# The last context key of the cross attention: from a scaled add on VectorE to a fifth matmul on TensorE

## The chip, the cores and the metric

The kernel runs as one program on 1 core of one Trainium2 chip. The metric is the device time of an execution in microseconds. Of a program on several cores it would be that of the slowest; here there is only one.

## The reference, cut to what matters

The input x has 32 sequences of 32 tokens with 128 features; a context of 257 rows of 128 features belongs to each sequence. Two layers follow: cross attention, RWKV mixing and a mixture of 8 experts, then a post-norm block with self attention, cross attention and a dense MLP, a helical attention, and a mixture of 16 experts. The two cross attentions are what the change is about:

```python
def _L0_xattn_ref(x, w1, w2):            # called with w1 = w2 = ctx_1024, [32, 257, 128]
    h = jnp.einsum('eth,efh->etf', x, w1)
    g = jax.nn.gelu(h, approximate=True)
    out = jnp.einsum('etf,efh->eth', g, w2)
    return out
...
def attention(Q, K, V, causal):          # in L1: attention(y, Z, Z, causal=False), Z = ctx_1024
    scores = jnp.einsum('bqd,bkd->bqk', Q, K) / jnp.sqrt(jnp.asarray(d_k, Q.dtype))
    ...
    w = jax.nn.softmax(scores, axis=-1)
    return jnp.einsum('bqk,bkd->bqd', w, V)
...
x = x + _L0_xattn_ref(_layernorm(x, axis=-1), ctx_1024, ctx_1024)
x = x + _L0_attn_ref(_layernorm(x, axis=-1), ...)
```

257 is two blocks of 128 keys and one key more. That last key is handled by itself.

## The kernel before

The 1024 tokens lie on 128 partitions as NT = 8 tiles; a tile holds SPT = 4 sequences of T = 32 tokens. Each engine has its own program, written out by hand in the order in which it runs, and the engines meet at semaphores. Nothing reorders the work.

`cross(call)` is one cross attention, over the 8 tiles. Call 0 is the first stage of the kernel (with GELU for the softmax), call 1 lies in the second layer. For a tile t:

- **scores(t)** on TensorE (L333): four matmuls, one for each sequence, 32 rows each, against 257 keys, into `bank[2 + u % 2]`.
- ScalarE turns them into weights `cprobs(t)` (L792 GELU in call 0, L881 exp in call 1), and increments `c_probs`. In call 1 VectorE has first found the row maximum (`top(t)`, L1157 and L1158, semaphore `c_max`).
- **turn_probs(t)** on TensorE (L344): two 128x128 transposes of the first 256 keys' weights into `bank[4 + u % 2]`; `c_ptr`.
- VectorE copies the transposed weights to SBUF (`cpT(t)`, L1189); `c_pT`.
- **weigh(t)** on TensorE (L355): eight matmuls, of 32 output rows each, weights times context rows; `c_out`.
- **result(t)** on VectorE (L1174 in call 0, L1176 in call 1): adds it to the running sum; `c_x`. In call 1 it scales by the reciprocal of the softmax sum (L1164).

The 257th key goes another way. `spread_keys()` (L498 to L506) runs once at the start: TensorE turns the 0/1 table `seq4` (which token belongs to which sequence of its tile), ScalarE copies it (L782), two matmuls with `zlast` (the last context row of each sequence, 4 x 8 x 128) lay that row out for every token, and ScalarE copies the two halves to `zkey` (L787). `last_key(t)` on VectorE (L1167) then adds `zkey` times the weight of the 257th key to the sum before `result(t)` does; in call 1 it first multiplies the weight by the reciprocal sum (`pkey`, L1165).

TensorE goes through a call as scores(0), scores(1), and then for each t: turn_probs(t), scores(t + 2), weigh(t - 1). VectorE goes for each t through last_key(t), the copy cpT(t), result(t - 2), and in call 1 top(t + 2).

SyncE issues all loads at the start in this order: x, the constants, zlast, then zT and z of each tile (`z_loaded[t]`), then the parameters. GpSimd waits for the parameters and then increments `const_ready` (L1020), on which TensorE waits after cross(0).

Of the kernel before, what the change touches and what calls it, by code (L numbers as in the profile page):

```python
# [21 lines left out]
ALU = mybir.AluOpType  # L22
# [3 lines left out]
P = 128  # L26
# [3 lines left out]
HN = HT * P  # L30
# [36 lines left out]
def build(nc, d):  # L67
    with ExitStack() as ctx:
# [42 lines left out]
        zkey = sb("zkey", [P, NT, D])  # L111
        pkey = sb("pkey", [P, NT])
# [46 lines left out]
        cprobs = lambda t: work[:, t * 260:t * 260 + S]  # L159
        cpT = lambda t: work[:, 2200 + t * 256:2200 + (t + 1) * 256]  # L160
        zlast, seqT = work[0:SPT, 5000:5000 + NT * D], work[0:SPT, 6100:6100 + P]
# [50 lines left out]
        def parts_of(w):  # L212
# [13 lines left out]
        c_scores, c_max, c_probs, c_key, c_ptr, c_pT, c_out, c_x = (  # L226
            sem("c_" + n) for n in ("scores", "max", "probs", "key", "ptr", "pT", "out", "x"))
        k_turned, k_seq, k_spread, k_key = (sem("k_" + n) for n in ("turned", "seq", "spread", "key"))
# [43 lines left out]
        def _(sp):  # L272
# [3 lines left out]
            sp.dma_start(zlast[:, :], d["zlast"].rearrange("s t h -> s (t h)")).then_inc(zl_loaded, 16)  # L276
# [26 lines left out]
        def _(pe):  # L303
# [20 lines left out]
            def cross(call):  # L324

                def scores(t):
                    u = NT * call + t
                    pe.wait_ge(z_loaded[t], 32)
                    if u >= 2:
                        pe.wait_ge(c_probs, u - 1)  # L330
                    for j in range(SPT):
                        b = SPT * t + j
                        last = pe.matmul(bank[2 + u % 2][T * j:T * j + T, 0:S], YT[:, b * T:(b + 1) * T], zT[:, b, :],  # L333
                                         start=True, stop=True)
                    last.then_inc(c_scores, 1)

                def turn_probs(t):
                    u = NT * call + t
                    pe.wait_ge(c_probs, u + 1)
                    if u >= 2:  # L340
                        pe.wait_ge(c_pT, u - 1)
                    b = bank[4 + u % 2]
                    for c in range(2):
                        last = pe.transpose(blk(b, c), blk(cprobs(t), c), ident)  # L344
                    last.then_inc(c_ptr, 1)

                def weigh(t):
                    u = NT * call + t
                    pe.wait_ge(c_pT, u + 1)
                    if u >= 2:  # L350
                        pe.wait_ge(c_x, u - 1)
                    o = bank[6 + u % 2]
                    for j in range(SPT):
                        for c in range(2):
                            last = pe.matmul(o[T * j:T * j + T, 0:D], cpT(t)[:, c * P + T * j:c * P + T * j + T],  # L355
                                             z[:, SPT * t + j, c, :], start=c == 0, stop=c == 1)
                    last.then_inc(c_out, 1)

                scores(0)
                scores(1)  # L360
                for t in range(NT + 1):
                    if t < NT:
                        turn_probs(t)
                    if t + 2 < NT:
                        scores(t + 2)
                    if t >= 1:
                        weigh(t - 1)
# [130 lines left out]
            def spread_keys():  # L498

                pe.transpose(bank[6][0:SPT, 0:P], ccol("seq4"), ident).then_inc(k_turned, 1)  # L500
                pe.wait_ge(zl_loaded, 16)
                pe.wait_ge(k_seq, 1)
                for h in range(2):
                    pe.matmul(bank[4 + h], seqT[:, :], zlast[:, h * HN:(h + 1) * HN], start=True, stop=True)\
                        .then_inc(k_spread, 1)

            pe.wait_ge(con_loaded, 16)
            spread_keys()
# [4 lines left out]
            pe.wait_ge(k_key, 2)  # L513
# [234 lines left out]
        def _(act):  # L748
# [32 lines left out]
            act.wait_ge(k_turned, 1)  # L781
            act.activation(seqT[:, :], bank[6][0:SPT, 0:P], ACT.Copy).then_inc(k_seq, 1)  # L782
            inverse_std(0, 1)
            act.preload_act_table(ACT.Gelu_apprx_tanh)
            for h in range(2):
                act.wait_ge(k_spread, h + 1)
                act.activation(half(zkey, h), bank[4 + h], ACT.Copy).then_inc(k_key, 1)  # L787
# [320 lines left out]
        def _(dve):  # L1108
# [45 lines left out]
            def cross(call):  # L1154
# [6 lines left out]
                def last_key(t):  # L1161
                    v, weight = (X, Y2)[call][:, t, :], cprobs(t)[:, S - 1:S]
                    if call == 1:
                        step(dve.reciprocal(ssum[:, t:t + 1], ssum[:, t:t + 1]))  # L1164
                        step(dve.tensor_tensor(pkey[:, t:t + 1], weight, ssum[:, t:t + 1], ALU.mult))  # L1165
                        weight = pkey[:, t:t + 1]
                    dve.scalar_tensor_tensor(v, zkey[:, t, :], weight, v, ALU.mult, ALU.add).then_inc(c_key, 1)  # L1167

                def result(t):
                    dve.wait_ge(c_key, NT * call + t + 1)  # L1170
# [11 lines left out]
                for t in range(NT + 2):  # L1182
                    if t < NT:
                        u = NT * call + t
                        dve.wait_ge(c_probs, u + 1)
                        last_key(t)
                        dve.wait_ge(c_ptr, u + 1)
                        b = bank[4 + u % 2]
                        dve.tensor_copy(cpT(t), b[:, 0:2 * P]).then_inc(c_pT, 1)  # L1189
# [60 lines left out]
            dve.wait_ge(k_key, 2)  # L1250
# [434 lines left out]
```

## Time and profile before

| | us |
|---|---|
| time, median of 3 runs | 615.43 (613.88 to 618.26) |
| time of the profiled execution | 618.26 |
| span of the profiled execution | 616.5 |
| TensorE busy | 465.7 (76% of the span) |
| VectorE busy | 447.8 (73%) |
| ScalarE busy | 302.1 (49%) |
| GpSimd busy | 108.8 (18%) |
| cross(0), first scores to last result | 12.61 to 32.17 |
| cross(1), first scores to last result | 282.66 to 300.77 |

The span is the time between the first and the last instruction that the profile shows. The execution's own time is 1.8 us longer. The busy shares are means over the whole kernel; the two calls of cross() together are 37.7 us of it, and only what they do to the end of the last `result` can move what follows.

### The profile page before, as it was taken

How to read it: one execution, taken by the hardware profiler on the slowest of the kernel's cores; microseconds unless marked ns; L12 is line 12 of the kernel's file. 1: busy time of each engine (PE TensorE's matmuls, PEld its weight loads, DVE VectorE, ACT ScalarE, POOL GpSimd, SP SyncE). 2: the span in 40 equal slices, each digit the busy share in tenths (PEclk: the TensorE clock that was granted, in tenths of full speed). 3: DMA queues.
4: the chain of work that ended last, by engine and by line, in shares of the span. 5: the costliest groups of instructions: out<-in, count | busy, mean ns of one | idle time of the engine just before them, and what ended most of it. 6: DMA issues, size and time to landing. Idle time of an engine off the chain costs nothing.

```text
span 616.5 us, 9031 instructions
## 1 busy us (share of the span) xinstructions
PE 465.7 (76%) x2922; PEld 346.4 (56%) x2939; DVE 447.8 (73%) x1013; ACT 302.1 (49%) x555; POOL 108.8 (18%) x104
## 2 busy tenths in 40 slices
PE   5752137999999999437486578999874439999996
PEld 2321135777777777333244558888863417777774
DVE  3489855888888886556876855788756366899895
ACT  4234033666766665322123326755642106777774
POOL 1000040122221110000080202211110320343220
PEclk9966556999999999655787859999987558999999
DMA  8920001111001100000000000000000011111001
GB/s 328 426 106 0 0 10 42 52 51 51 32 20 51 51 15 1 0 0 2 1 0 2 1 1 2 2 2 1 2 1 30 5 35 34 36 34 68 34 0 36
DMA packets 7423, 24.08 MB, mean 39 GB/s; under 512 B 774, under 2 KB 2998, under 8 KB 7260
## 3 DMA queue, kind: packets, MB, share of 16 engines
q1 hardware_dynamic: 7388, 23.63, 10.4%
q8 instruction: 20, 0.33, 0.2%
q14 instruction: 15, 0.12, 0.1%
HBM read 23.11 MB, written 0.52 MB: 38 GB/s over the span
## 4 chain that ended last, share of the span: by engine, by line
PE 52%; DVE 25%; ACT 9%; issue 7%; DMA 3%; SPq 2%; POOL 1%; DVEq 0%; another core or an unknown queue 0%; POOLq 0%; ACTq 0%
PE pair L320 13%; PE pair L322 11%; PE pair L321 11%; DVE pl L1354 4%; DMA mb<-in_mb 3%; PE pair L640 2%; PE turn L314 2%; DVE st L1122 2%; ACT work L837 1%; PE pair L371 1%; ACT work L905 1%; DVE work L1298 1%; ACT YT L760 1%; DVE arena L1459 1%; PE pair L620 1%
## 5 line engine op out<-in xcount | busy, mean ns | idle before, releaser
L1354 DVE TENSOR_TENSOR pl<-work,ph 128x512 fp32r<-128x512 f32 x64 | 63.3, 989 | 0.1
L1336 DVE TENSOR_TENSOR work<-work,pair 128x512 f32<-128x512 f32 x64 | 43.8, 684 | 26.9 <-PE pair L322 19.5
L986 ACT ACTIVATE work<-pair,vec 128x512 f32<-128x512 f32 x64 | 44.0, 688 | 38.9 <-PE pair L322 32.3
L320 PE MATMUL pair<-yTh,wh 128*128 128x512 f32 x128 | 61.5, 480 | 0.0
L850 ACT ACTIVATE ph<-work 128x512 fp32r<-128x512 f32 x64 | 40.4, 631 | 42.5 <-DVE work L1336 35.7
L1558 DVE TENSOR_TENSOR work<-work,turn 128x512 f32<-128x512 f32 x64 | 43.7, 683 | 16.6 <-ACT work L986 15.5
L321 PE MATMUL pair<-yTl,wh 128*128 128x512 f32 x128 | 51.6, 403 | 0.0
L322 PE MATMUL pair<-yTh,wl 128*128 128x512 f32 x128 | 51.5, 403 | 0.0
L1034 POOL TENSOR_TENSOR wl<-wraw,wh 128x512 fp32r<-128x512 f32 x24 | 30.9, 1290 | 106.5 <-ACT wh L829 106.5
L320 PE MATMUL pair<-ph,wh 128*128 128x512 f32 x96 | 39.9, 415 | 4.4 <-DVE pl L1354 3.5
L837 ACT ACTIVATE work<-pair 128x512 f32<-128x512 f32 x64 | 38.2, 596 | 2.7 <-PE pair L322 1.9
L322 PE MATMUL pair<-ph,wl 128*128 128x512 f32 x96 | 37.8, 393 | 0.0
L321 PE MATMUL pair<-pl,wh 128*128 128x512 f32 x96 | 37.6, 392 | 0.0
L640 PE MATMUL pair<-arena 64*128 64x128 f32 x512 | 34.1, 285 | 4.4 <-ACT work L915 4.1
L1459 DVE SCALAR_TENSOR_TENSOR arena<-work,pair 128x256 f32<-128x256 f32 x64 | 22.5, 414 | 20.4 <-ACT work L906 20.2
L314 PE MATMUL turn<-con,Y 128*128 128x128 f32 x56 | 14.0, 408 | 29.9 <-issue 15.3
L640 PEld LDWEIGHTS pair<-arena 64*128 64x128 f32 x512 | 31.0, 194 | 7.1 <-ACT work L915 5.7
L1071 POOL TENSOR_TENSOR work<-work 128x512 f32<-128x512 f32 x16 | 20.4, 1279 | 77.6 <-ACT work L900 77.6
L767 ACT ACTIVATE ry<-mv,eps 128x8 f32<-128x8 f32 (+1 forms) x12 | 3.6, 298 | 60.6 <-DVE mv L1125 60.6
L1027 POOL TENSOR_TENSOR yTl<-YT,yTh 128x512 fp32r<-128x512 f32 x6 | 7.6, 1267 | 136.0 <-ACT yTh L774 136.0
L760 ACT ACTIVATE YT<-turn 128x512 f32<-128x512 f32 x16 | 9.5, 596 | 40.2 <-PE turn L314 40.2
L314 PEld LDWEIGHTS turn<-con,Y 128*128 128x128 f32 x56 | 9.8, 207 | 33.8 <-issue 16.3
(261 smaller groups left out, 1226.8 us busy)
## 6 DMA issues: line engine op xcount, KB each, us to landing
wraw<-in_w SPq DMA_DIRECT2D x8, 768.0 KB, 4.3
arena<-in_zT SPq DMA_DIRECT2D x8, 514.0 KB, 10.3
arena<-in_z SPq DMA_DIRECT2D x8, 512.0 KB, 11.1
wraw<-in_w SPq DMA_DIRECT2D x8, 512.0 KB, 3.2
mat<-in_mat SPq DMA_DIRECT2D x1, 2571.5 KB, 18.8
row<-in_row SPq DMA_DIRECT2D x1, 576.0 KB, 18.1
X<-in_x SPq DMA_DIRECT2D x1, 512.0 KB, 4.1
out_x<-X SPq DMA_DIRECT2D x2, 256.0 KB, 2.5
```

Source lines behind the costliest of these rows:

```text
L314: last = pe.transpose(blk(bank[n % 2], i), src(i), ident)
L320: pe.matmul(out, ah, bh, start=start, stop=False)
L321: pe.matmul(out, ah, bl, start=False, stop=False)
L322: return pe.matmul(out, al, bh, start=False, stop=stop)
L640: last = pe.matmul(pair[2][:, j, (2 * i + k) * P:(2 * i + k + 1) * P], a[rows, cols], b[rows, cols], start=n == 0, stop=n == 1, skip_group ...
L837: act.activation(act_out[q % 2], bank[2 + q % 2], ACT.Silu).then_inc(m["act"], 1)
L850: act.activation(ph[q % 2][:, :], prod[q % 4], ACT.Copy).then_inc(m["hi"], 1)
L986: act.activation(act_out[q % 2], bank[2 + q % 4], ACT.Relu, bias=vec[:, bass.ds(at, 1)])\
L1034: pool.tensor_tensor(wl[k][:, cols], wraw[:, cols], wh[k][:, cols].bitcast(F32), ALU.subtract)\
L1336: dve.tensor_tensor(prod[q % 4], act_out[q % 2], bank[4 + q % 2], ALU.mult).then_inc(m["mul"], 1)
L1354: dve.tensor_tensor(pl[q % 2][:, :], prod[q % 4], ph[q % 2][:, :].bitcast(F32), ALU.subtract)\
L1558: dve.tensor_tensor(prod[q % 4], act_out[q % 2], bank[h], ALU.mult).then_inc(m["mul"], 1)
```

## The change

The 257th key is no longer laid out ahead of time and added by VectorE. Its weight is spread over four columns by VectorE (`clast`: `seq4` times the weight, 128 x 4), transposed by TensorE beside the other weights (a third transpose in turn_probs), copied by VectorE (`clastT`, 4 x 128), and multiplied with `zlast` on TensorE: one matmul of 4 rows by 128 columns that opens the sum into which the eight matmuls of weigh(t) add. `spread_keys()` with its ScalarE copies, `zkey`, `last_key` and `pkey` go. `zlast` gets a tile of its own. TensorE's turn_probs(t) and scores(t + 2) wait on VectorE's `c_last` where they waited on ScalarE's `c_probs`.

```diff
-        zkey = sb("zkey", [P, NT, D])
-        pkey = sb("pkey", [P, NT])
+        zlast = sb("zlast", [SPT, NT, D])
...
+        clast = lambda t: work[:, 2100 + t * SPT:2100 + (t + 1) * SPT]
...
-        zlast, seqT = work[0:SPT, 5000:5000 + NT * D], work[0:SPT, 6100:6100 + P]
+        clastT = lambda t: work[0:SPT, 4300 + t * P:4300 + (t + 1) * P]
...
                     if u >= 2:
-                        pe.wait_ge(c_probs, u - 1)
+                        pe.wait_ge(c_last, u - 1)
...
                 def turn_probs(t):
                     u = NT * call + t
-                    pe.wait_ge(c_probs, u + 1)
+                    pe.wait_ge(c_last, u + 1)
...
                     for c in range(2):
-                        last = pe.transpose(blk(b, c), blk(cprobs(t), c), ident)
-                    last.then_inc(c_ptr, 1)
+                        pe.transpose(blk(b, c), blk(cprobs(t), c), ident)
+                    pe.transpose(b[0:SPT, 2 * P:3 * P], clast(t), ident).then_inc(c_ptr, 1)
...
                     o = bank[6 + u % 2]
+                    pe.matmul(o[:, 0:D], clastT(t), zlast[:, t, :], start=True, stop=False, skip_group_check=True)
                     for j in range(SPT):
                         for c in range(2):
                             last = pe.matmul(o[T * j:T * j + T, 0:D], cpT(t)[:, c * P + T * j:c * P + T * j + T],
-                                             z[:, SPT * t + j, c, :], start=c == 0, stop=c == 1)
+                                             z[:, SPT * t + j, c, :], start=False, stop=c == 1, skip_group_check=True)
...
             pe.wait_ge(con_loaded, 16)
-            spread_keys()
...
-            act.wait_ge(k_turned, 1)
-            act.activation(seqT[:, :], bank[6][0:SPT, 0:P], ACT.Copy).then_inc(k_seq, 1)
             inverse_std(0, 1)
             act.preload_act_table(ACT.Gelu_apprx_tanh)
-            for h in range(2):
-                act.wait_ge(k_spread, h + 1)
-                act.activation(half(zkey, h), bank[4 + h], ACT.Copy).then_inc(k_key, 1)
...
                 def result(t):
-                    dve.wait_ge(c_key, NT * call + t + 1)
                     dve.wait_ge(c_out, NT * call + t + 1)
...
                         dve.wait_ge(c_probs, u + 1)
-                        last_key(t)
+                        dve.tensor_scalar(clast(t), ccol("seq4"), cprobs(t)[:, S - 1:S], None, ALU.mult)\
+                            .then_inc(c_last, 1)
+                        if call == 1:
+                            step(dve.reciprocal(ssum[:, t:t + 1], ssum[:, t:t + 1]))
                         dve.wait_ge(c_ptr, u + 1)
                         b = bank[4 + u % 2]
+                        dve.tensor_copy(clastT(t), b[0:SPT, 2 * P:3 * P])
                         dve.tensor_copy(cpT(t), b[:, 0:2 * P]).then_inc(c_pT, 1)
```

Two places show how the order of the instructions changes. The first is TensorE in cross(0), from turn_probs(1) to the start of turn_probs(2); `pair` is the PSUM tile of the banks, `arena` holds the context and `work` the weights. Before:

```order
L344 MATMUL pair<-con,work 128x128 [waits c_probs]
L344 MATMUL pair<-con,work 128x128
L333 MATMUL pair<-arena,YT 32x257 [waits c_probs,z_loaded3]
L333 MATMUL pair<-arena,YT 32x257 x3
L355 MATMUL pair<-arena,work 32x128 [waits c_pT]
L355 MATMUL pair<-arena,work 32x128 x7
L344 MATMUL pair<-con,work 128x128 [waits c_pT,c_probs]
```

And with the change:

```order
L343 MATMUL pair<-con,work 128x128 [waits c_last]
L343 MATMUL pair<-con,work 128x128
L344 MATMUL pair<-con,work 4x128
L332 MATMUL pair<-arena,YT 32x257 [waits c_last,z_loaded3]
L332 MATMUL pair<-arena,YT 32x257 x3
L352 MATMUL pair<-zlast,work 128x128 [waits c_pT]
L355 MATMUL pair<-arena,work 32x128 x8
L343 MATMUL pair<-con,work 128x128 [waits c_pT,c_last]
```

A third, narrow transpose ends turn_probs, a 128-column matmul stands between scores and weigh, and turn_probs waits on VectorE's c_last in the place of ScalarE's c_probs.

The second is VectorE in cross(1), one tile from the moment at which its weights are there, and then the maximum of the tile two later. Before:

```order
L1164 RECIPROCAL ssum<-ssum 128x1 [waits c_probs]
L1165 TENSOR_TENSOR pkey<-work,ssum 128x1 [waits dve_step]
L1167 SCALAR_TENSOR_TENSOR Y2b<-zkey,pkey,Y2b 128x128 [waits dve_step]
L1189 COPY work<-pair 128x256 [waits c_ptr]
L1176 SCALAR_TENSOR_TENSOR Y2b<-pair,ssum,Y2b 128x128 [waits c_out,c_key]
L1157 TENSOR_REDUCE nmx<-pair 128x1 [waits c_scores]
L1158 TENSOR_SCALAR nmx<-nmx 128x1 [waits dve_step]
```

And with the change:

```order
L1162 TENSOR_SCALAR work<-con,work 128x4 [waits c_probs]
L1165 RECIPROCAL ssum<-ssum 128x1
L1168 COPY work<-pair 4x128 [waits c_ptr,dve_step]
L1169 COPY work<-pair 128x256
L1152 SCALAR_TENSOR_TENSOR Y2b<-pair,ssum,Y2b 128x128 [waits c_out]
L1142 TENSOR_REDUCE nmx<-pair 128x1 [waits c_scores]
L1143 TENSOR_SCALAR nmx<-nmx 128x1 [waits dve_step]
```

Three instructions ahead of the wait on c_ptr have become two, the first of which releases the transposes that VectorE then waits for, and a second, narrow copy has come in behind that wait.

## Rows read from the trace of the kernel before

**Rows 1.** The page, part 4: who holds the chain that ended last

```profile
PE 52%; DVE 25%; ACT 9%; issue 7%; DMA 3%; SPq 2%; POOL 1%; DVEq 0%; another core or an unknown queue 0%; POOLq 0%; ACTq 0%
```

**Rows 2.** Waits, 10 to 37 us: us in total, times, longest

```profile
PE pair L333 <- DMA arena<-in_z: 4.0, 4, 1.5
```

**Rows 3.** Timeline of cross(0) and behind it: start, duration, engine, line [idle before]

```profile
12.61 1.94 PE L333 MATMUL pair<-arena,YT 128*32 128x257 f32 x16 [0.69 <-ACT YT L760]
...
27.38 0.64 PE L333 MATMUL pair<-arena,YT 128*32 128x257 f32 x8 [1.47 <-DMA arena<-in_z]
...
28.43 0.44 PE L344 MATMUL pair<-con,work 128*128 128x128 f32 x2
...
29.39 0.44 PE L344 MATMUL pair<-con,work 128*128 128x128 f32 x2
...
31.88 0.29 DVE L1174 TENSOR_TENSOR X<-pair,X 128x128 f32<-128x128 f32 x1 [0.99 <-PE pair L355]
...
35.80 2.14 DVE L1137 TENSOR_SCALAR Y<-X,mv,ry 128x128 f32<-128x128 f32 x8
```

**Rows 4.** The chain that ended last, 0 to 90 us: start, us, what

```profile
16.64 18.75 DMA mb<-in_mb
...
37.02 1.10 PE turn L314 x4
```

**Rows 5.** Timeline of TensorE in cross(1)

```profile
285.15 0.69 PE L344 MATMUL pair<-con,work 128*128 128x128 f32 x2 [0.55 <-ACT work L881]
285.77 1.08 PE L333 MATMUL pair<-arena,YT 128*32 128x257 f32 x8
286.79 0.69 PE L344 MATMUL pair<-con,work 128*128 128x128 f32 x2
...
289.29 0.69 PE L344 MATMUL pair<-con,work 128*128 128x128 f32 x2
...
291.57 0.44 PE L344 MATMUL pair<-con,work 128*128 128x128 f32 x2
...
292.98 0.44 PE L344 MATMUL pair<-con,work 128*128 128x128 f32 x2
...
294.39 0.44 PE L344 MATMUL pair<-con,work 128*128 128x128 f32 x2
...
297.62 0.44 PE L344 MATMUL pair<-con,work 128*128 128x128 f32 x2 [0.36 <-ACT work L881]
```

**Rows 6.** Line L344 in cross(1): duration in ns, min/median/max

```profile
L344 PE MATMUL pair<-con,work x16: 272/328/477, 285.1 to 297.8; 128*128 128x128 f32 x16
```

**Rows 7.** Timeline, TensorE's weight loads behind weigh

```profile
294.39 0.20 PEld L344 LDWEIGHTS pair<-con,work 128*128 128x128 f32 x2 [0.20 <-issue]
```

**Rows 8.** Timeline of VectorE, one tile of cross(1) and the last result

```profile
295.77 0.42 DVE L1189 COPY work<-pair 128x256 f32<-128x256 f32 x1
296.11 0.34 DVE L1176 SCALAR_TENSOR_TENSOR Y2b<-pair,ssum,Y2b 128x128 f32<-128x128 f32 x1
296.37 0.42 DVE L1157 TENSOR_REDUCE nmx<-pair 128x1 f32<-128x257 f32 x1
...
296.89 0.15 DVE L1164 RECIPROCAL ssum<-ssum 128x1 f32<-128x1 f32 x1
...
297.27 0.35 DVE L1167 SCALAR_TENSOR_TENSOR Y2b<-zkey,pkey,Y2b 128x128 f32<-128x128 f32 x1
297.54 0.42 DVE L1189 COPY work<-pair 128x256 f32<-128x256 f32 x1
...
300.42 0.35 DVE L1176 SCALAR_TENSOR_TENSOR Y2b<-pair,ssum,Y2b 128x128 f32<-128x128 f32 x1 [0.70 <-PE pair L355]
```

**Rows 9.** Busy time by stretch of cross(1): window, then each engine's busy us, PEclk

```profile
282.60:291.30 8.70, 8.09 (x74) 3.57 (x78) 5.68 (x22) 2.27 (x9) 0.00 (x0) 0.50 0.01 3
291.30:300.80 9.50, 7.44 (x142) 4.31 (x134) 8.28 (x35) 2.26 (x8) 0.00 (x0) 1.00 0.01 2
```

**Rows 10.** Timeline: a short VectorE operation from SBUF

```profile
303.15 0.17 DVE L1130 TENSOR_SCALAR ve<-mv 128x8 f32<-128x8 f32 x1
```

More of the change, by code:

```diff
@@ L225, in build @@
         y_hi, y_lo = sem("y_hi"), sem("y_lo")
-        c_scores, c_max, c_probs, c_key, c_ptr, c_pT, c_out, c_x = (
-            sem("c_" + n) for n in ("scores", "max", "probs", "key", "ptr", "pT", "out", "x"))
-        k_turned, k_seq, k_spread, k_key = (sem("k_" + n) for n in ("turned", "seq", "spread", "key"))
+        c_scores, c_max, c_probs, c_last, c_ptr, c_pT, c_out, c_x = (
+            sem("c_" + n) for n in ("scores", "max", "probs", "last", "ptr", "pT", "out", "x"))
         r_decay = sem("r_decay")
@@ L275, in _ @@
             sp.dma_start(con[:, :], d["con"]).then_inc(con_loaded, 16)
-            sp.dma_start(zlast[:, :], d["zlast"].rearrange("s t h -> s (t h)")).then_inc(zl_loaded, 16)
+            sp.dma_start(zlast[:, :, :], d["zlast"]).then_inc(zl_loaded, 16)
             for t in range(NT):
@@ L496, in moe1 @@
                 turn_back(m)
[L498 to L502, printed above, removed]
-                for h in range(2):
-                    pe.matmul(bank[4 + h], seqT[:, :], zlast[:, h * HN:(h + 1) * HN], start=True, stop=True)\
-                        .then_inc(k_spread, 1)
             pe.wait_ge(con_loaded, 16)
-            spread_keys()
             for h in range(2):
@@ L512, in _ @@
             pe.wait_ge(feat_ready, n)
-            pe.wait_ge(k_key, 2)
+            pe.wait_ge(zl_loaded, 16)
             cross(0)
@@ L780, in _ @@
             act.wait_ge(eps_ready, 1)
-            act.wait_ge(k_turned, 1)
-            act.activation(seqT[:, :], bank[6][0:SPT, 0:P], ACT.Copy).then_inc(k_seq, 1)
             inverse_std(0, 1)
             act.preload_act_table(ACT.Gelu_apprx_tanh)
-            for h in range(2):
-                act.wait_ge(k_spread, h + 1)
-                act.activation(half(zkey, h), bank[4 + h], ACT.Copy).then_inc(k_key, 1)
             for h in range(2):
@@ L1159, in top @@
                         .then_inc(c_max, 1)
[L1161 to L1167, printed above, removed]
                 def result(t):
-                    dve.wait_ge(c_key, NT * call + t + 1)
                     dve.wait_ge(c_out, NT * call + t + 1)
@@ L1249, in _ @@
             layernorm((0, 1), X, Y)
-            dve.wait_ge(k_key, 2)
+            dve.wait_ge(con_loaded, 16)
             cross(0)
```

## The prediction

> **What bounds the kernel now.** I read the chain first: it lies on TensorE for 52% and on VectorE for 25% of the span [rows 1], almost all of it outside the two calls of cross(). So the question is what the change does to the moment at which each call's last result lands, since the layernorm behind either call needs all eight.
>
> In cross(0) the waits and the timeline say that the context loads set the pace: TensorE's scores waited 4.0 us for them in four waits [rows 2], and scores(7), the last, began only at 27.38, when its load had landed [rows 3]. Everything before that has slack. The first scores, at 12.61, waited for the transposed input (YT), not for `zkey` [rows 3]. From 27.38 on nothing is late but the work itself: turn_probs(6) at 28.43, turn_probs(7) at 29.39, last result 31.88 to 32.17. Behind it come VectorE's layernorm and TensorE's transposes at 37.02, which need half of the output of the operation that began at 35.80 (four of its eight parts, so about 36.9). The parameter load that the chain names landed at 16.64 + 18.75 = 35.39 [rows 3, 4], 1.5 us earlier. So whatever cross(0) loses at its end moves all that follows; if it gained, at most 1.5 us would count.
>
> In cross(1) there are no loads. Up to about 291.3 TensorE runs at a granted clock of 0.50 (1.2 GHz) and is busy 8.09 of 8.70 us: it is the bound, with 2.50 us from turn_probs(1) to turn_probs(2). From there on it has 1.00 (2.4 GHz), takes 1.41 us for a tile (292.98 to 294.39), and soon VectorE's queue is the bound: 1.77 us from copy to copy (295.77 to 297.54), with its instructions back to back [rows 5, 8, 9]. The decisive point of this stage is that the two queues run side by side. turn_probs waits only for ScalarE's weights, and VectorE finds the transposes done when it gets to its copy.
>
> **The change, part by part.** *The head.* `spread_keys` and its three ScalarE copies go. They ended before the first scores, and behind those stand the loads; I put the gain at 0. Without that cover it would be some 0.4 us (TensorE's head matmuls held its first transposes for about that long), and it would be lost again by the second tile at the latest [rows 2, 3].
>
> *VectorE's work for each tile.* In cross(1) last_key goes: reciprocal to last_key takes 0.38 us from start to start, last_key to copy 0.27, in all 0.65 [rows 8]. In come `clast`, 128x4, with the reciprocal, and `clastT`. A short operation takes 0.17 us [rows 10]; I take 0.16 for clast, which holds VectorE's queue for 0.07. The trace has no VectorE copy of 4x128 out of PSUM. It lies between the short operation's 0.17 and the 0.42 of the 128x256 copy; I take 0.28, since the columns are 128, and 0.20 from its start to the next, because VectorE starts the next one before the last ends, 0.34 for 0.42 [rows 8]. So VectorE has less to do. If only its queue counted, the change would gain: 1.77 - 0.65 + 0.07 + 0.20 + 0.15 for the reciprocal = 1.54 us a tile.
>
> *The new wait.* But clast(t) now stands in VectorE's queue ahead of the wait for the very transposes that it releases, and behind copy, result and top of the tile before. The handshake goes to and fro once a tile, and nothing of VectorE's hides it. At the full clock, from clast(t) to clast(t + 1): clast 0.16, on to TensorE 0.06, three transposes, back 0.04, clastT 0.20, cpT 0.34, result 0.26, top 0.52 [rows 8]. Two transposes take 0.44 and one alone 0.27, so a further one adds 0.17: three are 0.61 [rows 5, 6]. The sum is 2.19 us a tile against 1.77 or 1.41. In the last tile there is no top: 1.67.
>
> *TensorE's own work.* Each tile gains a third transpose, 0.17 at the full clock, and the matmul with `zlast`. For that I take the step of one 128-column matmul to the scores behind it: 0.41 at 1.2 GHz (two take 285.15 to 285.77 = 0.62, and each further one 0.21, since four last 1.10 and two 0.69) and, for want of a row, 0.27 at 2.4 GHz, a lone one's duration, plus 0.10 for getting into it. Weight loads show such a pause where 32-column and 128-column work meet: 0.20 us ahead of turn_probs' loads [rows 4 to 7]. A tile then takes TensorE 2.50 + 0.21 + 0.51 = 3.22 us at the low clock and 1.41 + 0.17 + 0.37 = 1.95 at the high one: at the high one still less than the 2.19 of the handshake.
> The Trainium skill ("TensorEngine Tiling (Array Packing)", Key Properties) says that a change of tiling mode drains TensorE, and this change puts two such changes into each tile, where scores and weigh followed each other in one mode. The pause ahead of turn_probs agrees. Without that rule a low-clock tile would cost some 0.25 us less; the high-clock ones would not move.
>
> *The sum in cross(1).* turn_probs(0) waits for clast(0), which VectorE can issue at 285.20, when the second maximum is through: 285.41 instead of 285.15. turn_probs(1) now has to wait for clast(1), which stands behind top(2), which needs scores(2): 0.62 + 0.21 + 1.08 + 0.04 + 0.52 + 0.16 + 0.06 = 2.7 us after turn_probs(0) instead of 1.64, so 288.1, 1.3 us late. turn_probs(2) follows 3.22 later (291.3, 2.0 late). Before, the clock rose about here, after TensorE had worked nearly without a gap from 285.15. It now has a gap of about 1 us ahead of turn_probs(1), so I take one more tile at the low clock: turn_probs(3) at 294.55, 3.0 late. Three tiles of 2.19 and one of 1.67 (294.55 + 8.24) lead to turn_probs(7) at 302.8 (before: 297.62, 5.2 late). From there: transposes 0.61 + 0.04, copies 0.54, result(5) with the way to TensorE 0.45, zlast 0.27, weigh 0.67, on to VectorE 0.10 and the last result 0.35: 3.0 us, an end at 305.8 against 300.77. That is **5.1 us**. If the clock rises at the old moment, it is 4.0.
>
> *The sum in cross(0).* The loads still set scores(7) to 27.38. One zlast ahead of turn_probs(6) moves that to 28.7; its answer is in at 29.4; clastT, cpT, result(4), clast(7) and the way take 0.20 + 0.34 + 0.26 + 0.22, so turn_probs(7) begins at 30.4 instead of 29.39. The same 3.0 us behind it give 33.4 against 32.17: **1.3 us**, all of it on the path, since the parameters were there at 35.39. The tiles before have 2.55 us each between loads, more than 2.19, as long as the clock is up.
>
> **Sum:** 5.05 + 1.26 = 6.3 us. The profiled execution took 618.26 (span 616.5), so it would take 624.6; on the median of the three runs, 615.43, that is 621.7. The runs differ by 4.4 us among themselves; about 1%, 6.2 us, is what a measurement of this kernel can tell from no change. My forecast lies just on that line.
>
> **Rivals.** *The clock rises late.* If TensorE stays at 1.2 GHz to the end of cross(1), the tiles stay at 3.22: turn_probs(7) at 306.6, a tail of 3.9, an end at 310.5, 9.7 us late; with 1.3 from cross(0) that is 11.0, or 626.4. For it: the gap ahead of turn_probs(1). Against it: behind that gap TensorE would be busy without a break, as it was when the clock rose before [rows 5, 9]. The Trainium skill ("TensorE: Matmul & The Clock Gate", Part 4) says that transposes don't count as busy work for the clock in the same way. The trace doesn't decide that: the rise in cross(1) came with transposes and other matmuls mixed.
>
> *A small loss.* If the clock rises by the time turn_probs(1) starts, the two following tiles cost 2.19 each, and cross(1) ends at about 303.7, 2.9 late. If the copy of 4x128 costs as little as the short operation as well, a tile loses 0.1 less, and the whole is some 3.5 us, 619.
>
> *Not slower.* VectorE's queue gets shorter, 1.54 for 1.77. That pays from the point on where VectorE finds the transposes done within 0.2 us of clast. TensorE would have to answer in 0.2 instead of the 0.71 that the rows give (0.06 + 0.61 + 0.04); then five tiles of 0.2 gain about 1 us, with the head at most 1.4, and the time is 614.4. For it speaks only that the reciprocal lies in that wait; against it, that three transposes can't be shorter than one, 0.27 [rows 6].
>
> **How the numbers follow.** Forecast (621.7, by itself 619.5 to 624): 0.65. Late clock, 626.4: 0.15. Small loss, 619: 0.15. Not slower, 614.4: 0.05. The bound of 1% lies at 621.6, so half of the forecast's case and all of the late clock are beyond it: 0.33 + 0.15 = 0.48 slower. Faster by over 1% needs 609.3, which no case gives: 0.02. The rest, 0.50, is within 1%. The range takes in the small loss with its bounds and the late clock: 617 to 627.
>
> **What would show it.** In the profile of the changed kernel VectorE should wait 0.6 to 0.9 us for TensorE's transposes ahead of each clastT in cross(1), and its tiles should be about 2.2 us apart at the full clock. Those waits for TensorE (L1169's forerunner L1189 had 0.2 us in all) should sum to some 5 us or more. cross(1) should last 23 us in place of 18.1, cross(0) should still wait for its loads and end at about 33.4, and the stages behind should be as long as before. I am wrong if the tiles of cross(1) stay at 1.8 us or less, if scores(7) of cross(0) begins later than its load, or if the later stages, where the clock also changes, move by more than 2 us.

## The result and the profile after

The change made the kernel slower: 631.9 us, median of 4 runs (628.49 to 633.1), against 615.54 us (613.88 to 618.26, 4 runs). The ratio is 1.0271, 95% interval 1.0218 to 1.0326. The forecast was 621.7 with a range to 627; the time lies outside it, and beyond the 626.4 of the rival "the clock rises late" too. The profiled execution took 637.19 us with a span of 635.4, 18.9 us more than that of before; by the medians it is 16.4. Ratios here and below compare fast executions alone, those within 1.5% of the fastest of their kernel, while medians take in all, which leaves out of the ratios three of the ten executions of e1_handshake, two of the ten of e11_zlast_warm, one of the twelve of e5_warm_before and two of the four of e6_zlast, so that this one has no interval.

Where those 18.9 us lie can be read from the times at which the two calls of cross() begin and end:

| stage, us | before | after | difference |
|---|---|---|---|
| start to the last result of cross(0) | 32.17 | 37.96 | +5.8 |
| from there to the first scores of cross(1) | 250.5 | 250.2 | -0.3 |
| cross(1) | 18.11 | 31.04 | +12.9 |
| from there to the end of the span | 315.7 | 316.2 | +0.4 |

So everything lies in the two calls, as forecast, and most of it in cross(1). The stretches of cross(1) after, with the columns of [rows 9] (window, busy us of TensorE, its weight loads, VectorE, ScalarE, GpSimd, then PEclk, the granted clock of TensorE, and the share and GB/s of the loads):

```profile
288.20:303.00 14.80, 13.05 (x97) 5.44 (x97) 6.67 (x29) 2.83 (x10) 0.00 (x0) 0.50 0.01 2
303.00:319.30 16.30, 15.80 (x136) 8.72 (x136) 6.72 (x29) 1.70 (x6) 0.00 (x0) 0.50 0.01 1
```

Before, the second half of the stage had a granted clock of 1.00 [rows 9]. Now it is 0.50 (1.2 GHz) for all 31 us, although TensorE is busy for 28.9 of them. One tile of the timeline of TensorE, from turn_probs to turn_probs:

```profile
304.60 0.69 PE L343 MATMUL pair<-con,work 128*128 128x128 f32 x2
305.08 0.42 PE L344 MATMUL pair<-con,work 128*4 128x128 f32 x1
305.43 1.08 PE L332 MATMUL pair<-arena,YT 128*32 128x257 f32 x8
306.45 0.79 PE L352 MATMUL pair<-zlast,work 4*128 4x128 f32 x2
307.17 1.10 PE L355 MATMUL pair<-arena,work 128*32 128x128 f32 x16
308.20 0.69 PE L343 MATMUL pair<-con,work 128*128 128x128 f32 x2
```

A tile takes 3.60 us (304.60 to 308.20), TensorE's work back to back; before it was 2.50 at this clock and 1.41 at the full one [rows 5]. The matmul with zlast stands in the record as two, as all f32 matmuls here do (8 for the four of scores), and holds the queue for 0.72 us (306.45 to 307.17). The waits of the same stage, in us in total, times, longest:

```profile
DVE work L1168 <- PE pair L344: 12.6, 8, 1.8
PEld pair L352 <- DVE work L1169: 4.1, 5, 0.8
```

VectorE waits 12.6 us for the transposes; it had waited 0.2 us in all for them. Only a part of that is the price of the handshake: TensorE itself waited for clast only ahead of turn_probs(0) and turn_probs(1), 1.7 us in all, and from there on it was busy back to back, so that VectorE's waits of 1.8 us are those of a queue that is not the bound. In cross(0), the chain of after from the last context load on reads so:

```profile
10.91 17.95 DMA arena<-in_z
...
28.90 0.64 PE pair L332 x8
29.55 0.41 PE pair L352 x2
...
31.48 0.72 PE pair L352 x2
32.20 1.03 PE pair L355 x16
```

Two things came together. The last load was there at 28.86 instead of 27.4, which is 1.5 us of the 5.8. And the zlast matmul's step goes from 0.41 to 0.72 us within it: the clock fell at about 30.3, behind the wait of 2.1 us for that load (1.00 from 28.90 to 30.30, 0.50 from 30.30 to 38.00). From scores(7) to the last result it was 9.1 us instead of 4.8.

### The profile page after: what moved, and what is told of

Its sections match the earlier page's. It is cut to its first block, busy times and chain, and to the rows that moved or that the text cites. A ratio compares the mean times of both kernels' runs of the same rounds, so it can differ in the third digit from the quotient of the medians.

```text
span 635.4 us, 9114 instructions
## 1 busy us (share of the span) xinstructions
PE 482.2 (76%) x2965; PEld 355.3 (56%) x2982; DVE 448.1 (71%) x1021; ACT 300.6 (47%) x552; POOL 108.9 (17%) x104
## 4 chain that ended last, share of the span: by engine, by line
PE 56%; DVE 23%; ACT 8%; issue 7%; DMA 3%; SPq 1%; POOL 1%; DVEq 0%; another core or an unknown queue 0%; ACTq 0%; POOLq 0%
PE pair L319 12%; PE pair L321 11%; PE pair L320 11%; DVE pl L1334 4%; DMA arena<-in_z 3%; PE pair L630 2%; PE turn L313 2%; PE pair L355 2%; DVE st L1107 1%; PE pair L332 1%; PE pair L352 1%; ACT work L822 1%; PE pair L371 1%; ACT work L890 1%; DVE work L1278 1%
## 5 line engine op out<-in xcount | busy, mean ns | idle before, releaser
L1316 DVE TENSOR_TENSOR work<-work,pair 128x512 f32<-128x512 f32 x64 | 43.8, 685 | 26.6 <-PE pair L321 19.3
L313 PEld LDWEIGHTS turn<-con,Y 128*128 128x128 f32 x56 | 9.6, 207 | 42.1 <-issue 25.8
## 6 DMA issues: line engine op xcount, KB each, us to landing
row<-in_row SPq DMA_DIRECT2D x1, 576.0 KB, 18.1
```

What stands on the lines that cost most here:

```text
L313: last = pe.transpose(blk(bank[n % 2], i), src(i), ident)
L1316: dve.tensor_tensor(prod[q % 4], act_out[q % 2], bank[4 + q % 2], ALU.mult).then_inc(m["mul"], 1)
```

## The experiments

Before any of them ran, the theories were these. **A**: TensorE's added work keeps the clock at 0.50 in cross(1). **B**: the gaps of the new handshake do. The diffs are against the changed kernel, unless they say before. Ratios are to the kernel before, run beside it on the same chip; in the four groups of runs its median was 617.21, 617.41, 616.54 and 616.16 us. The executions of one kernel spread by some 1%: 23 of the kernel before in one group took 612.85 to 621.0 us, at mean granted clocks of 0.841 to 0.863. So verdicts rest on the stage times, each from one profiled execution, and on the ratios beside them.

| run | cross(1), us | PEclk at its end | median, us | ratio (95%) |
|---|---|---|---|---|
| before | 18.1 | 1.00 | 615.54 | 1 |
| after | 31.0 | 0.50 | 631.9 | 1.0271 (1.0218 to 1.0326) |
| e0_none | 16.6 | 1.00 | 614.65 | 0.9952 (0.9924 to 0.9979) |
| e1_handshake | 19.8 | 1.00 | 620.06 | 1.0021 (0.9978 to 1.0064) |
| e2_pework | 29.8 | 0.50 | 628.02 | 1.0166 (1.0117 to 1.0216) |
| e6_zlast | 28.1 | 0.50 | 628.69 | none |
| e7_third | 17.4 | 1.00 | 616.96 | 1.0001 (0.9967 to 1.0035) |
| e3_zpad | 25.8 | 1.00 | 626.2 | 1.0147 (1.0093 to 1.0200) |
| e9_128rows | 24.0 | 1.00 | 625.11 | 1.0133 (1.0088 to 1.0178) |
| e8_4rows32 | 66.7 | 0.50 | 685.01 | 1.1102 (1.1052 to 1.1152) |
| e4_warm_after | 29.6 | 0.50 | 628.37 | 1.0226 (1.0169 to 1.0283) |
| e12_128rows_warm | 20.2 | 1.00 | 623.68 | 1.0122 (1.0098 to 1.0146) |
| e11_zlast_warm | 17.0 | 1.00 | 621.44 | 1.0039 (0.9985 to 1.0092) |
| e5_warm_before | 16.1 | 1.00 | 613.74 | 0.9940 (0.9911 to 0.9968) |
| e10_best | 16.5 | 1.00 | 615.91 | 1.0003 (0.9975 to 1.0030) |

### Handshake or TensorE's work: e0_none, e1_handshake, e2_pework

**e0_none** leaves the 257th key out:

```diff
-                        dve.tensor_scalar(clast(t), ccol("seq4"), cprobs(t)[:, S - 1:S], None, ALU.mult)\
-                            .then_inc(c_last, 1)
-                        dve.tensor_copy(clastT(t), b[0:SPT, 2 * P:3 * P])
-                    pe.transpose(b[0:SPT, 2 * P:3 * P], clast(t), ident).then_inc(c_ptr, 1)
-                    pe.matmul(o[:, 0:D], clastT(t), zlast[:, t, :], start=True, stop=False, skip_group_check=True)
-                    pe.wait_ge(c_last, u + 1)     # and u - 1
+                    pe.wait_ge(c_probs, u + 1)    # and u - 1
```

> The changed kernel with the 257th key left out altogether (no clast, no third transpose, no clastT copy, no zlast matmul; TensorE waits on the weights themselves). It is the floor that both kernels share. Both theories expect the clock to rise in cross(1) as it did before: TensorE is busy in the old pattern, and VectorE has 0.65 us less a tile. cross(1) 17 us, time 613 to 615, no slower than before.

cross(1) lasted 16.6 us, and the whole was 0.5% faster than before. That is the floor: the kernel before pays 1.5 us of cross(1) for its last key.

**e1_handshake** is the same, but keeps clast and the waits on c_last:

```diff
-                        dve.tensor_copy(clastT(t), b[0:SPT, 2 * P:3 * P])
-                    pe.transpose(b[0:SPT, 2 * P:3 * P], clast(t), ident).then_inc(c_ptr, 1)
-                    pe.matmul(o[:, 0:D], clastT(t), zlast[:, t, :], start=True, stop=False, skip_group_check=True)
```

> The changed kernel with the handshake alone: VectorE computes clast and TensorE waits for it, but the third transpose, the clastT copy and the zlast matmul are left out (so the 257th key's share is missing). Theory A (the added TensorE work, three instructions a tile with their pauses, keeps the granted clock at 0.50 through cross(1)): the clock rises as before, a tile costs about 1.9 us at the full clock, cross(1) lasts 19 to 20 us, time 616 to 618. Theory B (the gaps of the handshake keep the clock down): cross(1) stays at 0.50, a tile costs 2.5 us, cross(1) lasts 23 to 24 us, time 621 to 624.

Theory A's stage came: 19.8 us, the clock up in the second half. The median of 620.06 us lies above its 616 to 618; the ratio can't be told from 1. The windows of its cross(1):

```profile
282.70:291.00 8.30, 6.49 (x54) 2.65 (x54) 3.76 (x16) 2.14 (x9) 0.00 (x0) 0.50 0.01 3
291.00:302.60 11.60, 8.60 (x156) 4.85 (x155) 7.65 (x32) 2.40 (x10) 0.00 (x0) 0.99 0.01 1
```

TensorE is busy for less of this stage than before, 78% of the first stretch and 74% of the second (before 93% and 78% [rows 9]), and the clock rose all the same, at 291.2, 8.5 us into the stage; before it was at 291.3, 8.6 us into it. So the gaps of the handshake don't by themselves keep it down, and theory B falls. The handshake costs 3.2 us over the floor.

**e2_pework** does the opposite, it keeps TensorE's work and drops clast and its wait:

```diff
-                        dve.tensor_scalar(clast(t), ccol("seq4"), cprobs(t)[:, S - 1:S], None, ALU.mult)\
-                            .then_inc(c_last, 1)
-                    pe.wait_ge(c_last, u + 1)     # and u - 1
+                    pe.wait_ge(c_probs, u + 1)    # and u - 1
-                    pe.transpose(b[0:SPT, 2 * P:3 * P], clast(t), ident).then_inc(c_ptr, 1)
+                    pe.transpose(b[0:SPT, 2 * P:3 * P], ccol("seq4"), ident).then_inc(c_ptr, 1)
```

> The changed kernel with the added TensorE work alone: third transpose (of the constant seq4 instead of the weights, so the 257th key's weight is taken as 1), clastT copy and zlast matmul stay; clast goes, and TensorE waits on the weights themselves. Theory A: cross(1) stays at 0.50 with some 3.6 us a tile and lasts 30 us, time 629 to 633. Theory B: the clock rises after three or four tiles, cross(1) lasts 21 to 22 us, time 618 to 620.

29.8 us at 0.50 throughout, and 1.7% slower (a median of 628.02 us for 629 to 633). That is theory A.

### Which part of the work: e6_zlast, e7_third

**e6_zlast** keeps only the 4-row matmul, with a tile `seqZ` of zeros for its stationary operand, the one that TensorE holds while the other streams through. **e7_third** keeps only the third transpose (of seq4) and the copy behind it.

```diff
# e6_zlast
-                    pe.transpose(b[0:SPT, 2 * P:3 * P], clast(t), ident).then_inc(c_ptr, 1)
-                        dve.tensor_copy(clastT(t), b[0:SPT, 2 * P:3 * P])
-                    pe.matmul(o[:, 0:D], clastT(t), zlast[:, t, :], start=True, stop=False, skip_group_check=True)
+                    pe.matmul(o[:, 0:D], seqZ[:, :], zlast[:, t, :], start=True, stop=False, skip_group_check=True)
# e7_third
-                    pe.transpose(b[0:SPT, 2 * P:3 * P], clast(t), ident).then_inc(c_ptr, 1)
+                    pe.transpose(b[0:SPT, 2 * P:3 * P], ccol("seq4"), ident).then_inc(c_ptr, 1)
-                    pe.matmul(o[:, 0:D], clastT(t), zlast[:, t, :], start=True, stop=False, skip_group_check=True)
```

> The changed kernel with the zlast matmul alone: its stationary tile is a constant of zeros, so the 257th key's share is missing; no clast, no third transpose, no clastT copy, and TensorE waits on the weights themselves. If it is the 4-row matmul between scores and weigh that keeps the granted clock at 0.50 (theory A1), cross(1) stays there, a tile costs about 3.3 us, cross(1) lasts 27 us, time 625 to 628. If it is the third transpose (theory A2), the clock rises as before, cross(1) lasts 19 us, time 617.

> The changed kernel with the third transpose and the clastT copy alone (it turns the constant seq4; no zlast matmul, so the 257th key's share is missing; no clast, no handshake). Theory A1: the clock rises within cross(1) as before, cross(1) lasts 18 to 19 us, time 616 to 618. Theory A2: it stays at 0.50, a tile costs 2.7 us, cross(1) lasts 24 us, time 623.

The windows of cross(1) of e6_zlast:

```profile
281.80:296.00 14.20, 13.61 (x110) 5.99 (x110) 6.04 (x23) 3.40 (x12) 0.00 (x0) 0.50 0.01 2
296.00:310.00 14.00, 13.47 (x118) 7.29 (x114) 4.85 (x18) 1.13 (x4) 0.00 (x0) 0.50 0.00 1
```

And of e7_third:

```profile
281.20:287.90 6.70, 6.15 (x54) 2.60 (x54) 3.57 (x13) 1.70 (x6) 0.00 (x0) 0.50 0.02 4
287.90:298.60 10.70, 9.72 (x170) 5.52 (x162) 8.37 (x36) 2.83 (x10) 0.00 (x0) 0.95 0.01 2
```

TensorE was busy for 96% of cross(1) with the zlast matmul and stayed at 1.2 GHz, and the median of the four executions is 1.8% above before. With the third transpose the clock rose at 288.9, 7.7 us into the stage, no later than before (8.6); the first microsecond of the second stretch is still at 0.50. It is theory A1.

### Its rows or its shape: e9_128rows, e3_zpad, e8_4rows32

The zlast matmul uses 4 rows (the partitions of its two operands, over which it sums), and it stands as a 128-column shape between two 32-column ones. **e9_128rows** pads it to 128 rows with zeros and leaves the shape of the columns and the place. **e3_zpad** pads it too and splits it into four of 32 columns, the shape of scores and weigh. **e8_4rows32** splits it, but keeps 4 rows.

```diff
# e9_128rows: zlast and clT (which clastT writes into) have 128 partitions, cleared by VectorE
+                    pe.matmul(o[:, 0:D], clT[:, t * P:(t + 1) * P], zlast[:, t, :], start=True, stop=False,
+                              skip_group_check=True)
# e3_zpad
                     for j in range(SPT):
+                        pe.matmul(o[T * j:T * j + T, 0:D], clT[:, t * P + T * j:t * P + T * j + T],
+                                  zlast[:, t, :], start=True, stop=False)
# e8_4rows32
                     for j in range(SPT):
+                        pe.matmul(o[T * j:T * j + T, 0:D], clastT(t)[:, T * j:T * j + T], zlast[:, t, :],
+                                  start=True, stop=False)
```

> The full change, but the zlast matmul has 128 rows (124 of zeros) and keeps its 128 columns, so it has the shape of the transposes and stands between scores and weigh with the same two changes of shape. Theory P: with all rows in use the clock rises, cross(1) lasts 24 to 27 us, time 623 to 627. Theory Q: it stays at 0.50, cross(1) 29 to 31 us, time 629 to 633.

> The changed kernel, whose zlast matmul is written as four matmuls of 128 rows (124 of them zero) and 32 columns, the shape of scores and weigh, so that no other tile shape stands between scores and weigh; the handshake and the third transpose stay. Theory A, if the pauses and the low use of the array by the 4-row matmul are what counts: the clock rises within cross(1), cross(1) lasts 23 to 25 us, time 621 to 624. Theory B: it stays at 0.50, cross(1) lasts 28 us or more, time above 627.

> The full change, but the zlast matmul is split into four, each of 4 rows and the 32 output rows of one sequence. It takes few rows of the array as in the change, and another shape than scores and weigh. Theory P (the few rows that the 4-row matmul uses keep the clock down): cross(1) stays at 0.50 as with the change, 29 to 31 us, time 629 to 633. Theory Q (what counts is the shape of all 128 columns, with its pauses before and behind): the clock rises, cross(1) lasts 24 to 26 us, time 624 to 627.

The timeline of TensorE in e9_128rows, at the low clock:

```profile
290.80 1.08 PE L336 MATMUL pair<-arena,YT 128*32 128x257 f32 x8
291.81 0.80 PE L356 MATMUL pair<-zlast,clT 128*128 128x128 f32 x2
292.54 1.10 PE L359 MATMUL pair<-arena,work 128*32 128x128 f32 x16
293.57 0.69 PE L347 MATMUL pair<-con,work 128*128 128x128 f32 x2
```

The padded matmul takes as long as the one of 4 rows, 0.73 us from 291.81 to 292.54 against 0.72, and turn_probs follows at the same distance. In cross(1) the order, the handshake and the durations are those of the change; only the number of rows differs (outside this stage e9_128rows also clears the padded tiles). Yet the second stretch of its cross(1) has a granted clock of 0.93 where the change had 0.50:

```profile
294.50:308.40 13.90, 12.48 (x173) 6.99 (x173) 8.89 (x38) 2.26 (x8) 0.00 (x0) 0.93 0.00 1
```

The rise came at 296.4, 12.0 us into the stage. Theory P holds: 24.0 us instead of 31.0, 1.3% over before instead of 2.7%, with intervals that don't meet (1.0088 to 1.0178, 1.0218 to 1.0326). In the profiles of the change, e2, e4, e6 and e8, all with 4-row matmuls, the clock never rose within cross(1); in those of before, e0, e1, e7, e3 and e9, without them or with padded ones, it always did. Nor is it the zeros: the 4-row matmul of e6_zlast has a stationary operand of zeros, those of e2_pework and of the change have not. Taking out the change of shape as well, in e3_zpad, brought nothing more (25.8 us). e8_4rows32 can't decide between P and Q, as it does both: it stayed at 0.50, but it also changes shape eight times a tile, and each pair of a 4-row matmul and its two matmuls of weigh took 1.55 us, so that a tile took some 8 us. Its 66.7 us are far outside either expectation, which had priced the changes of shape at nothing much; cross(0) too ended 19.3 us later than before, at 51.4. For zlast and weigh of one tile TensorE took 6.2 us here at 0.50, and 2.7 in e3_zpad at the same clock (291.39 to 294.11 there): 3.5 us for eight changes of shape. That makes some 0.4 each, an estimate that puts the whole difference down to them. So a change of shape does cost, but e9_128rows shows that it is not what held the clock.

### Starting at the full clock: e4_warm_after, e11_zlast_warm, e12_128rows_warm

Ahead of cross(1) TensorE stands idle for 7.4 us. These runs fill that with 16 matmuls whose results are not used. e4 has the full change behind them, e11 what e6_zlast has, e12 what e9_128rows has.

```diff
+            pe.wait_ge(a_y2, 2)
+            for _ in range(16):
+                pe.matmul(bank[6], identb[:, :], g3b[:, 0:HN], start=True, stop=True)
             for h in range(2):
                 n = turn4(lambda i: Y2[:, h * HT + i, :])
```

> The change, with 16 matmuls (bf16, 128x512, into a bank that weigh(0) opens anew) put ahead of cross(1), where TensorE stood idle for 7.4 us while VectorE works out the layernorm; their results are not used. They raise the clock before the stage starts. If the 4-row matmuls only fail to raise the clock, it stays at 1.00 once it is there: tiles of 2.2 us, cross(1) 18 to 20 us, time 620 to 622. If they also let it fall, cross(1) falls back to 0.50 after some tiles, as cross(0) did at about 30 us, and lasts 23 to 28 us, time 624 to 629.

> The 4-row zlast matmul alone (its stationary tile zeros, so the 257th key's share is missing; no third transpose, no handshake) behind the 16 unused matmuls, so that TensorE enters cross(1) at 1.00 and has no gap of the handshake. If the 4-row matmul only hinders the rise (theory R), the clock stays at 1.00, cross(1) lasts 15 to 17 us, time 613 to 616. If it also makes the clock fall (theory F), it is back at 0.50 after a few tiles, cross(1) lasts 20 us or more, time 619 or more.

> The full change with the zlast matmul of 128 rows behind the 16 unused matmuls. Theory R and F alike: the gaps of the handshake in the first two tiles may still drop the clock, as they did in the run with the 4-row matmul, but here it comes back: cross(1) 19 to 24 us, time 619 to 624. At the full clock all through it should show 2.2 us a tile, the handshake's price as it was worked out.

The windows of e4_warm_after:

```profile
281.70:286.40 4.70, 2.50 (x30) 1.09 (x30) 2.67 (x12) 1.59 (x7) 0.00 (x0) 0.99 0.00 2
286.40:311.40 25.00, 24.53 (x205) 12.59 (x202) 10.62 (x44) 2.93 (x12) 0.00 (x0) 0.50 0.01 1
```

cross(1) lasted 29.6 us, longer than either expectation. It entered at the full clock and lost it at 286.4, after a stretch in which TensorE was busy for 2.50 of 4.70 us while it waited for clast(0) and clast(1). The first zlast matmul comes only at 287.75, so it did not cause that fall. What it did was to keep the clock from coming back in the 25 us that followed, with TensorE busy for 98% of them. In e11_zlast_warm, which has no handshake, the clock stayed at 1.00 through all 17.0 us of the profiled execution with the 4-row matmuls in it. cross(0), which every run enters at the full clock, says the same where its tiles hold the most of them, in e8_4rows32:

```profile
13.00:51.50 38.50, 38.10 (x280) 19.29 (x272) 7.86 (x33) 4.38 (x9) 0.00 (x0) 1.00 0.59 239
```

In these stretches they did not make the clock fall; what they do is hinder the rise (theory R). That they never make it fall is not shown: the ten times of e11_zlast_warm run from 613.48 to 633.34 us, with a median of 621.44 above the 613 to 616 expected, and the one profile, of an execution of 616.49, doesn't explain the others.

In its profiled execution e12_128rows_warm kept the clock throughout. That was the shortest of five, 618.67 us at a mean granted clock of 0.867; the others took 623.05 to 626.03 at 0.847 to 0.856, and its ratio of 1.0122 is hardly below the 1.0133 of e9_128rows. So the unused matmuls are not shown to help the padded change. The profile shows the price of the handshake in its timeline of TensorE, line L347 being turn_probs:

```profile
291.75 0.44 PE L347 MATMUL pair<-con,work 128*128 128x128 f32 x2
...
293.99 0.44 PE L347 MATMUL pair<-con,work 128*128 128x128 f32 x2
...
296.22 0.43 PE L347 MATMUL pair<-con,work 128*128 128x128 f32 x2
```

2.24 and 2.23 us a tile, where 2.19 had been worked out. VectorE's waits for the transposes, 5.2 us in eight, the longest 0.7, are those that the prediction had named.

### A faster kernel: e5_warm_before, e10_best

**e5_warm_before** puts the same 16 matmuls into the kernel before. **e10_best** also lets VectorE copy the transposed weights ahead of last_key:

```diff
# e10_best, against before, beside the 16 matmuls
-                        dve.wait_ge(c_probs, u + 1)
-                        last_key(t)
                         dve.wait_ge(c_ptr, u + 1)
                         b = bank[4 + u % 2]
                         dve.tensor_copy(cpT(t), b[:, 0:2 * P]).then_inc(c_pT, 1)
+                        dve.wait_ge(c_probs, u + 1)
+                        last_key(t)
```

> The kernel before with the same 16 unused matmuls ahead of cross(1). The clock is at 1.00 from the start, TensorE's 2.5 us tiles become VectorE's 1.8 us tiles: cross(1) 15 us instead of 18.1, time 3 us below the kernel before (612 to 614). If the fillers delay the transposes behind them, or the clock falls again in the 1.4 us gap behind those, no change.

> The kernel before with the 16 unused matmuls and, in both calls of cross(), the copy of the transposed weights ahead of last_key in VectorE's queue. weigh(t) is released 0.3 us (call 0) or 0.65 us (call 1) earlier for each tile; what counts is the last one. cross(1) 14 to 15 us, cross(0) 0.3 us shorter, time 3 to 4 us below the kernel before.

The windows of e5_warm_before, from the fillers on:

```profile
270.00:284.30 14.30, 9.42 (x33) 4.72 (x32) 9.70 (x39) 2.30 (x5) 0.00 (x0) 0.67 0.00 0
284.30:300.50 16.20, 12.24 (x208) 6.72 (x208) 13.71 (x57) 4.48 (x16) 0.00 (x0) 1.00 0.01 3
```

cross(1) takes 16.1 us instead of 18.1, all of it at 2.4 GHz, and the kernel is 0.6% faster than before with an interval that lies below 1; the median, with all twelve executions, is 0.5% below. Of the 3 us expected, 2 came in the stage. e10_best gains 1.6 us in cross(1), for 3 to 4 expected, and nothing in time (0.9975 to 1.0030): the earlier copy didn't help. Five of its twelve executions had a mean granted clock of 0.846 to 0.851, where eleven of e5's twelve had 0.862 to 0.873; in which stage they lost it, no profile shows. As e10 has the same unused matmuls, the gain in time is seen in one of two kernels that have them.

## Why the prediction was wrong

**The place** was right: all of the loss lies in the two calls of cross(), and the stages between and behind moved by less than 0.5 us. The loads still paced cross(0) up to scores(7).

**The handshake** was right: 2.23 us a tile at the full clock for 2.19 (e12_128rows_warm), turn_probs(1) 2.8 us behind turn_probs(0) for 2.7 (291.02 to 293.80). Its terms were off by little: clast took 0.22 us, not 0.16, clastT 0.28 as taken.

**The step that failed** is "I take one more tile at the low clock". The clock did not rise one tile late; in cross(1) it did not rise at all. The prediction had that case as its rival, "the clock rises late", gave it 0.15, and spoke against it with the words that behind the gap "TensorE would be busy without a break, as it was when the clock rose before". TensorE was indeed busy without a break, for 97% of the second half. What the argument took for granted is that a busy TensorE is a busy TensorE. e6_zlast and e9_128rows show that it depends on what fills the time: with a 4-row matmul in each tile the clock stayed at 1.2 GHz, with the same matmul padded to 128 rows it rose. A look at the gap had been a look at the wrong thing, as e1_handshake, which has the gap and the rise, shows. Why the clock treats the two matmuls differently stays open.

With the clock given back the rest of the forecast comes out. In e9_128rows turn_probs(0) to turn_probs(7) start at 287.18, 289.97, 293.57, 296.81, 299.04, 301.27, 303.50 and 305.22: two tiles at the low clock, the second rising within it, then tiles of 2.23 and one of 1.72, where the forecast had 2.19 and 1.67. The stage takes 24.0 us for 23.2 forecast. The forecast had put the late rise down to the gap; e1_handshake has the gap and no delay, so here the number came right and its reason is not shown, which is luck.

**The size of zlast's matmul** was too small: its step was taken as 0.51 us at 1.2 GHz and 0.37 at 2.4; it measured 0.72 and 0.41. The price had come from transposes, which stand once in the record, while an f32 matmul stands twice. That is 0.21 of the 0.38 us by which the tile of 3.60 exceeds the 3.22 forecast. Most of the rest lies ahead of it. With the change 1.02 us pass from the start of scores to that of zlast (305.43 to 306.45); before it was 0.86 to weigh, which has the shape of scores:

```profile
287.40 1.08 PE L333 MATMUL pair<-arena,YT 128*32 128x257 f32 x8
288.26 1.09 PE L355 MATMUL pair<-arena,work 128*32 128x128 f32 x16
```

The rival's cross(1) was to be 9.7 us longer and the measured one is 12.9. Of the 3.2 between them 2.1 lie between turn_probs(1) and turn_probs(7) (293.80 to 314.39, 20.6 us for 18.5) and 0.9 in the tail (4.8 us for 3.9).

**The drain and the third transpose.** The Trainium skill ("TensorEngine Tiling (Array Packing)", Key Properties) says that a change of tiling mode drains TensorE. e8_4rows32 agrees, whose tile with its eight changes took 8.06 us (307.53 to 315.59) for the 3.60 of the change. The Trainium skill ("TensorE: Matmul & The Clock Gate", Part 4) says that transposes don't count as busy work for the clock in the same way. By that e7_third's clock could have risen late; it rose 7.7 us into the stage, and before it was 8.6. So no run here shows the third transpose to hinder it.

**cross(0)** lost 5.8 us for 1.3. 1.5 of that is a load that came later in this execution. For the rest the end of the stage ran at 0.50 from 30.3 on. The forecast is met where the clock held: e4_warm_after, which has the full change in this stage and a granted clock of 1.00 to its end, takes 6.1 us from scores(7) to the last result (27.06 to 33.20) against 4.8 before, 1.3 more. Where the clock fell behind the wait for the load, which happened with and without the change, the same piece took 6.6 and 7.0 us (e0, e5, without a zlast matmul in the tiles) and 8.0, 9.1 and 9.8 (e11, the change, e2, with the 4-row one). How much the change loses here on average stays open.

**Not faster** was right: VectorE's shorter queue bought nothing, since it waited 12.6 us for TensorE.

## What to carry to other kernels

Before work is moved onto TensorE, look at which stretches run at 1.2 GHz and ask whether the new instructions will let the clock come up: a matmul of 4 rows cost 0.72 us a tile by its own time, and another 7 us of the stage by the clock (31.0 us, against 24.0 when it was padded with zeros at the same duration). When two queues run side by side, count what stands between a release and the wait for its answer; an instruction that releases the work its own queue waits for next turns two overlapping queues into one. A TensorE that stands idle ahead of a stretch of small matmuls can be brought to its full clock by unused ones: in e5_warm_before that took cross(1) from 18.1 to 16.1 us and the time down by 0.6%, in e10_best the stage gained 1.6 us and the time nothing that can be measured.

## What the runs showed that was not expected

A matmul of 4 rows took as long as one of 128, 0.72 and 0.73 us with what stands around it at 1.2 GHz, so padding with zeros was free in duration. Four 4-row, 32-column matmuls a tile between other shapes made cross(1) 66.7 us long, 2.1 times that of the change. And the clock depended on where it stood: with TensorE busy for 25 us on end and 4-row matmuls among its work it never left 0.50 in e4_warm_after, while in e11_zlast_warm it stayed at 1.00 for 17.0 us with the same matmuls, and in cross(0) of e8_4rows32 for 38.5 us.
